# Splitting the row-maximum reduction of a BitLinear FFN in two, and spreading the weight steps of the attention differently

### Which function is being tuned?

```python
x = x + attn(layernorm(x), W_query, W_key, W_value)   # causal, 16 heads of 64, S = 2048, D = 1024
x = x + ffn(layernorm(x), w1, conv_w, conv_b, w2)     # hidden 4096

def act_quant(x):
    scale = 127.0 / clip(max(abs(x), axis=-1), 1e-05)
    return clip(round(x * scale), -128, 127) / scale
def weight_quant(w):
    scale = 1.0 / clip(mean(abs(w)), 1e-05)
    return clip(round(w * scale), -1, 1) / scale
def bit_linear(x, w):
    return act_quant(x) @ weight_quant(w).T
def ffn(x, w1, conv_w, conv_b, w2):
    h = bit_linear(x, w1)
    h = depthwise_conv1d(h, conv_w, conv_b)           # 3 taps along the sequence
    h = silu(h)
    return bit_linear(h, w2)                          # act_quant: maximum over all 4096 of |h|, per token
```

### What was edited?

Four edits. (1) `flush_pv` comes after score chunk 5 instead of 3, for all query tiles but the first. (2) In the last query tile, two weight steps follow each head pair instead of three; steps that are left follow the last PV. (3) VectorE reduces the first 16 hidden tiles of a group into `amx` once the product of tile 15 is there, ahead of the convolution of tile 16. (4) `emit_Bamax` reduces the other 16 into the PSUM tile `psNb` and takes the maximum of both.

```diff
                     for kc in range(KC):
                         emit_sc(t, hp, kc, KC, q0)
-                        if kc == 3:
+                        if kc == (3 if t == 0 else 5):
                             flush_pv()
                         emit_exp1(t, hp, kc)
...
                     pend[0] = (t, hp, PTp_A, PTp_B)
-                    emit_wsteps(3 if t == 3 else 2)
+                    emit_wsteps(2)
 
             flush_pv()
             emit_wsteps(len(wsteps))
...
                                 toks[("silu", g, hh)] = GE.emit(
                                     "tensor_tensor", hsl, cq, hsl, ALU.mult)
 
+                            if e == 3:
+                                @sec_v
+                                def _(ve, g=g):
+                                    for hq_ in (3, 7, 11, 15):
+                                        VE.wait(toks[("silu", g, hq_)])
+                                    if g >= 1:
+                                        VE.wait(toks[("amtr", g - 1)])
+                                        VE.wait(toks[("s2col", g - 1)])
+                                    srcA = hsil[:, 0:16 * GRP].rearrange(
+                                        "p (c s) -> p s c", c=16)
+                                    toks[("amaxpA", g)] = VE.emit(
+                                        "tensor_reduce", amx[:], srcA,
+                                        AX.X, ALU.max,
+                                        apply_absolute_value=True)
...
             def emit_Bamax(g):
                 @sec_v
                 def _(ve, g=g):
-                    for hh in (3, 7, 11, 15, 19, 23, 27, 31):
+                    for hh in (19, 23, 27, 31):
                         VE.wait(toks[("silu", g, hh)])
-                    src = hsil[:].rearrange("p (c s) -> p s c", c=32)
+                    VE.wait(toks[("amaxpA", g)])
+                    srcB = hsil[:, 16 * GRP:32 * GRP].rearrange(
+                        "p (c s) -> p s c", c=16)
+                    VE.emit("tensor_reduce", psNb[:, 0:GRP], srcB,
+                            AX.X, ALU.max, apply_absolute_value=True)
                     toks[("amaxp", g)] = VE.emit(
-                        "tensor_reduce", amx[:], src, AX.X, ALU.max,
-                        apply_absolute_value=True)
+                        "tensor_tensor", amx[:], amx[:], psNb[:, 0:GRP],
+                        ALU.max)
```

### What did one profiled run look like?

How to read it: one execution, slowest core, us unless ns; L and a number is a source line. 1 busy time by engine, 2 the same in 40 slices (tenths; PEclk the granted TensorE clock), 3 DMA queues, 4 the chain that set the end, 5 groups by cost and what they waited for, 6 DMA issues and landing times.

```text
span 2182.0 us, 23766 instructions; the slowest of 8 cores (2153.8 to 2182.0 us)
## 1 busy us (share of the span) xinstructions
PE 1105.6 (51%) x7038; PEld 601.0 (28%) x7038; DVE 1058.1 (48%) x2042; ACT 829.2 (38%) x904; POOL 280.3 (13%) x255
## 2 busy tenths in 40 slices
PE   0477884344554444343033436356464373857655
PEld 0233430122222212122022223233233242443422
DVE  1444333432355555552454645547456364666660
ACT  3100000878764555352134242451432615252622
POOL 0000000000000000000002311323113131142320
PEclk9988975555555556565566677678687787889787
DMA  7310010664433463431732230322313213142400
GB/s 221 110 39 20 1 51 27 215 229 148 162 111 121 125 213 125 136 127 70 229 115 79 68 114 20 125 88 77 96 39 126 70 57 116 52 152 64 129 20 20
DMA packets 108273, 224.03 MB, mean 103 GB/s; under 512 B 4593, under 2 KB 70258, under 8 KB 104050
## 3 DMA queue, kind: packets, MB, share of 16 engines
q1 hardware_dynamic: 94962, 172.18, 25.2%
q0 software_dynamic: 13184, 50.34, 6.7%
HBM read 188.94 MB, written 33.55 MB: 102 GB/s over the span
## 4 chain that ended last, share of the span: by engine, by line
DVE 33%; PE 22%; DMA 17%; ACT 15%; issue 10%; DVEq 1%; SPq 1%; ACTq 0%; POOL 0%; POOLq 0%
PE psQK L75 8%; DMA wbuf<-w1t 7%; PE psO L75 6%; DVE t1s L75 5%; DVE amx L75 5%; DVE hsil L75 4%; DVE smalls L75 4%; DMA wbuf<-w2t 4%; ACT PT L75 4%; PE psM L75 3%; DMA x1t<-x1scr 3%; ACT hf L75 3%; DVE tmpc L75 3%; DVE cbuf L75 3%; ACT hq L75 2%
## 5 line engine op out<-in xcount | busy, mean ns | idle before, releaser
L75 PE MATMUL psM<-xqT,t1b 128*128 128x258 bf16 x2048 | 334.0, 334 | 360.6 <-DVE cbuf L75 352.6
L75 ACT ACTIVATE PT<-psS,smalls 128x1024 bf16<-128x1024 f32 (+1 forms) x320 | 315.6, 986 | 247.5 <-PE psS L75 219.7
L75 PEld LDWEIGHTS psM<-xqT,t1b 128*128 128x128 bf16 x2048 | 235.6, 119 | 458.1 <-issue 391.1
L75 ACT ACTIVATE tmpc<-psM,convb_s,convw_s 128x256 f32<-128x256 f32 x256 | 144.5, 564 | 385.6 <-PE psM L75 256.3
L75 PE MATMUL psS<-qT,kT 64*128 64x512 bf16 x640 | 171.3, 541 | 215.9 <-ACT PT L75 215.7
L75 PE MATMUL psO<-t2T,hq 128*128 128x512 bf16 x1024 | 223.6, 381 | 35.2 <-ACT hq L75 35.2
L75 DVE SCALAR_TENSOR_TENSOR tmpc<-psM,convw_s,tmpc 128x256 f32<-128x256 f32 x256 | 123.7, 483 | 233.1 <-ACT tmpc L75 211.4
L75 POOL TENSOR_TENSOR hsil<-cbuf,hsil 128x1024 f32<-128x1024 f32 x64 | 150.4, 2351 | 538.8 <-ACT hsil L75 538.7
L75 PE MATMUL psPV<-vaug,PT 128*128 128x65 bf16 x2176 | 115.8, 236 | 134.3 <-DVE PT L75 134.3
L75 PEld LDWEIGHTS psPV<-vaug,PT 128*128 128x128 bf16 x2176 | 111.6, 127 | 148.9 <-issue 148.9
L75 ACT ACT_TABLE_LOAD x26 | 33.4, 1283 | 309.6 <-DVE nrm L75 159.3
(11 more groups left out here) (80 smaller groups left out, 1111.5 us busy)
## 6 DMA issues: line engine op xcount, KB each, us to landing
t1b<-t1scr SPq DMA_DIRECT2D x64, 1024.0 KB, 5.5
wbuf<-w1t SPq DMA_DIRECT2D x32, 1024.0 KB, 6.5
wbuf<-w2t SPq DMA_DIRECT2D x32, 1024.0 KB, 6.2
xstage<-x POOLq DMA_DIRECT2D x16, 512.0 KB, 4.1
x1st<-x POOLq DMA_DIRECT2D x4, 2048.0 KB, 10.6
x1scr<-x1st POOLq DMA_DIRECT2D x4, 2048.0 KB, 9.7
t1scr<-t1s SPq DMA_DIRECT2D x16, 512.0 KB, 3.7
t2scr<-t1s SPq DMA_DIRECT2D x16, 512.0 KB, 3.2
```

The lines of the kernel that those rows point to most:

```text
L75: inst = getattr(self.raw, name)(*a, **kw)
```

### How long did it take before?

| | |
|---|---|
| time, median of 2 | 2175.47 us (2174.66 to 2176.28) |
| profiled execution, its own time | 2183.55 us |
| its span on the slowest core (core 6) | 2182.0 us |
| spans of the 8 cores | 2153.8 to 2182.0 us |
| TensorE matmul busy | 1105.6 us, 51% |
| VectorE busy | 1058.1 us, 48% |
| ScalarE busy | 829.2 us, 38% |
| GpSimd busy | 280.3 us, 13% |
| chain that ended last | VectorE 33%, TensorE 22%, DMA 17%, ScalarE 15%, issue 10% |

### What was expected?

It took the attention's serial weight steps and the FFN's ring of ScalarE and VectorE to set the end. Terms: 2175 - 34 (attention) + 53 (FFN) = 2194 us; it predicted 2192 us, range 2165 to 2218 us.

### What happened to the run time?

The edit cost 1.2% of the run time.

The changed kernel took 2208.02 us (median of 11 runs, 2191.0 to 2226.75) against 2175.92 us for the kernel before (median of 10): ratio 1.0122, 95% interval 1.0087 to 1.0158. It is slower, by less than 2%. The ratio leaves out the slowest run of each kernel (2226.75 and 2210.55 us), and of the changed kernel's other ten, four lie between 2191 and 2193 us and six at 2201 us or more, with a granted TensorE clock of 0.700 to 0.710 on their slowest core instead of 0.711 to 0.714. The profiled execution took 2194.21 us, with a span of 2192.7 us, and lies near the lower end of its runs.

What follows compares the result with a forecast made beforehand.

Steps and rivals of the forecast that it cites:

- The stall per group: FFN, all eight token groups: the half reduce behind hidden tile 15 delays the next convolution 8.8 us each, 70 us lost.
- strongest counter-case: FFN: the half reduce hides in unseen slack beside ScalarE's quantizing, costing 3 us instead of 8.8; 2148 us, no separate chance.
- The group's end: FFN, group ends: the shorter reduce gives back 1.5 us in seven groups and 6.6 us in group 0, 17 us.
- The attention: Last query tile: with two weight steps per pair, the last PVs and x1 store run beside the string; gain 34 us.
- the tail behind the string: Attention's end: after the weight steps end near 991 us, 7 us for the last store and a little waiting, about 1000 us.
- The later flush: Attention: flushing PV two key chunks later should do almost nothing by itself.
- net loss in the FFN: FFN, all eight groups: 70 us of stalls less 17 us regained at the groups' ends, 53 us lost.

### Why was the prediction right?

**The main cause.** The kernel became slower because half of the maximum now stands between the convolutions of hidden tiles 15 and 16, in each of 8 groups. VectorE waits 3.93 us for the product of tile 15 and reduces for 7.00 us; the gap between the two convolutions is 11.04 us instead of 2.10. With this split alone, on top of the kernel before, the time rose to 2240.72 us, 1.0239 of that of the kernel before (1.019 to 1.0287); the seven stretches from the end of group 0 to the end of group 7 grew from 887.1 to 942.8 us. The attention's edits gave back most of it: alone they took the kernel to 2141.81 us, 0.9804 of the time before.

**The stall per group: forecast 8.8 us, measured 8.9 us.** The forecast held that the tile loop, in which each engine waits for the next, makes up for nothing of a stop of VectorE. That was right. TensorE filled its four PSUM banks and then idled 9.46 us; ScalarE idled 9.74 us, since its next tap needs the buffer that VectorE frees. Groups 1 to 7 grew by 53.1 us together on the slowest cores; the forecast was 8.8 - 1.5 = 7.3 us each, 51 us.

**What a reduce costs depends on its place and on what it waits for, more than on its length.** The forecast named as its strongest counter-case that the reduce hides beside ScalarE's quantizing. Behind tile 15 it doesn't: there ScalarE has only a sigmoid and two taps to do. One step later, behind tile 19, where VectorE idled 4.60 us in the kernel before, the same reduce cost 2.8 us, and the kernel took 2145.15 us, 0.9819 of the kernel before. Left behind tile 15 but over 12 tiles, so that it waits for no product, it cost 3.5 us, 5.4 us less than in the changed kernel: 3.8 us of wait and 1.6 us of reduce. That kernel took 2155.83 us, 0.986 of the kernel before.

**The group's end: forecast 1.5 us back, measured as such.** TensorE waited 1.50 us for the maximum before; now the maximum is ready 4.9 us before TensorE is done with the second product's matmuls, and VectorE waits for TensorE. In group 0, which has no such matmuls, TensorE's wait fell by 5.9 us, from 21.80 to 15.87 us; 6.6 us were forecast. Even placed well, the split wins nothing measurable over no split: 0.9819 with the half reduce behind tile 19, 0.9804 with the attention's edits and the whole reduce at the end.

**The attention: forecast 34 us, measured 33 to 36 us in the median of the cores.** The mechanism held: with two weight steps per head pair instead of three, the other work runs beside the string of steps instead of behind it. A weight step took 11.4 to 12.4 us in both kernels from 900 us on, and the string of them ends where it did (983.1 us in the changed kernel, whose first PV came 7.5 us earlier; 990.9 us before). What changed is what follows it: before, the masks, PV, 12 exponentials, PV and the x1 store (to 1034 us); now only a store of 2.88 us. On the slowest cores, from the first PV to the FFN the changed kernel took 613.4 us, the kernel with the attention's edits alone 615.8, with two steps per pair alone 608.5, and the kernel before 653.6, which is 38 to 45 us less; but core 6, from which the number before is taken, was that kernel's slowest in this stretch. In the median of the eight cores it took 609.7, 612.8, 610.3 and 646.2 us: 33 to 36 us less. On core 6 one term was mis-sized, the tail behind the string: the forecast put its end near 1000 us (7 us for the last store and a little waiting); it was 3 us of store, and the barrier opened at 986.4 us, or 994 us with the 7.5 us put back.

**The later flush: forecast almost nothing, measured 0.9975 (0.9952 to 0.9999) alone.** TensorE's wait for the masks ahead of PV, 134.3 us, looked like its target, but it stayed at 132.3 us with the later flush alone and fell to 64.4 us with two weight steps per pair alone, which took 2140.39 us, 0.9791 of the kernel before (0.9732 to 0.985). The masks were late because VectorE stood in three weight steps; where PV stands in TensorE's order didn't matter.

**The sum.** Forecast 2192 us; the fastest run took 2191.0 us, the profiled execution 2194.21 us, the median 2208.02 us. The terms came out one by one: 53 us of net loss in the FFN were forecast, and 56 us measured in the median of the cores (3.7 in group 0, 52.3 in the others); 34 us of gain in the attention were forecast, and 36 us measured. So it is no luck that the forecast meets the fastest runs. By the fastest runs the edits also add up: the split alone cost 55 us (2231.95 against 2176.65 us), the attention's edits alone gained 36 us (2140.83 us), and the changed kernel lost 18 us (2191.0 against 2173.16 us). The ratios add up less well: +2.39% and -1.96% make +0.4%, and the changed kernel measured +1.22%, each within about 0.4 to 0.5%. Most runs of the changed kernel lie above its fastest by 10 us and more, which the forecast did not foresee, while the kernel with the same attention and the half reduce behind tile 19 ran from 2142 to 2148 us. What spreads the runs was not tried and stays open.

### What carries over to other kernels?

Moving part of a long instruction away from a stage's end paid here only as far as somebody waited for it there: read that wait first (1.5 us, against 14.13 us of reduce). The part that is moved forward lands in another engine's loop, so put it where that engine idles anyway, behind inputs that are long there; by the fastest runs, each against that of the kernel before measured beside it, the split as changed cost 18 us together with the attention's edits, four tiles further on the same edits gained 34 us, and with the freshest four tiles left out of the first part they gained 24 us. And where a serial string of loads and vector work runs through a phase, spread it so that the phase's other work ends before the string does, not after.

### What did the runs show of the hardware?

The reduce reads `hsil` with a stride of 1 KB between the elements that it compares. Over 4096 elements per partition it took 7.00 us, over 8192 14.13 us, 1.7 ns for each element. The reduce of `x1t`, which reads neighbours and writes one result instead of 256, took 1.22 us for 1024 elements, 1.2 ns each with its fixed cost. The Trainium skill (VectorE: DVE Perf Modes, the perf-mode tier table) gives `tensor_reduce` the 1x mode alone, for bf16, fp32 and PSUM. At one element per cycle, and at the 0.96 GHz that the page gives VectorE, this would be an estimate of 4.3 us for 4096 elements; the strided reduce took 7.00 us, and the measurement decides. The Trainium skill (SBUF — State Buffer, Door 1: The DMA port swizzle) says that SBUF is read in 16-byte lines and that an access that crosses to a new line pays a penalty. These rows point the same way; no run here changed the layout alone, so the cause is not shown.

The half that writes its result to PSUM took 7.17 us in the mean and the half that writes to SBUF 7.00 us; placed behind tile 19, the half that writes to SBUF took 7.13 us, so the difference need not be PSUM's. In group 0, at whose end no second product runs, the half into PSUM took 7.01 us, and the full reduce of the kernel before 13.83 us instead of 14.12 to 14.13; what lengthens them beside other work was not tried. The maximum of both halves, with one input in PSUM, took 0.42 us for 256 elements: putting a partial result in PSUM cost next to nothing.
